# Expert tiles of 256 rows with the first layer's units in partitions

### What does this kernel compute?

```python
logits = (xf @ Wr + br) / TAU
top_val, top_idx = jax.lax.top_k(logits, 2)
top_w = jax.nn.softmax(top_val, axis=-1)
w = einsum('nke,nk->ne', one_hot(top_idx, 12), top_w)
h = einsum('nd,edh->enh', xf, We1) + be1[:, None, :]        # We1: 12 x 128 x 768
a, g = split(h, 2, axis=-1)
act = a * gelu(g)                                            # 384 units
yE = einsum('enh,ehd->end', act, We2) + be2[:, None, :]      # We2: 12 x 384 x 128
yr = einsum('end,ne->nd', yE, w)
```

### Which lines change?

A tile has 256 rows, and 43 tiles cover every split. In the first layer the expert's weights are the stationary operand, in six blocks of 128 units, and the 256 tokens are the columns, so that the activations come out with units in partitions, as the second layer needs them. The first layer's bias is a per-partition operand of the GELU and of VectorE's product, from a table `be1_col` that is built once, for all tiles, by small products with a one-hot matrix. The factor 64 of the scaled weights is taken out after the second layer. The registers are loaded for eight tiles at a time, and the tails that are zeroed have 256 rows.

```diff
+T_ROWS = 2 * P
+N_SLOT_TILES = 2 * TOKENS // T_ROWS + E - 1
+T_BLOCK = 8
+N_TABLE = N_SLOT_TILES + -N_SLOT_TILES % T_BLOCK
...
 # TensorE
+            pe.matmul(tile_ps[0:E, 0:N_TABLE], ones_f[0:1, 0:E], eid_m[:, :], start=True, stop=True).then_inc(eid_spread, 1)
+            pe.wait_ge(tile_hot_ready, 1)
+            for c in range(E_ROWS):
+                mm = pe.matmul(tile_ps[:, c * N_TABLE:(c + 1) * N_TABLE], be1_sb[:, c * P:(c + 1) * P], tile_hot[:, :],
+                               start=(c == 0), stop=(c == E_ROWS - 1), skip_group_check=True)
+            mm.then_inc(be1_done, 1)
...
-                pe.transpose(ex_ps[:, 0:P], xg[p][:, :], ident[:, :]).then_inc(xgT_done, 1)
+                for a in range(2):
+                    mm = pe.transpose(ex_ps[:, a * P:(a + 1) * P], xg[p][:, a, :], ident[:, :])
+                mm.then_inc(xgT_done, 1)
...
-                    pe.wait_ge(e_act_ready, i - 1)
-                    for c in range(3):
-                        mm = pe.transpose(et_ps[:, c * P:(c + 1) * P], e_act[p][:, c * P:(c + 1) * P], ident[:, :])
...
+                    e = expert_of(j - 2)
+                    pe.wait_ge(e_act_ready, 3 * (i - 1))
+                    if valid(i - 3, 0, N_SLOT_TILES):
+                        pe.wait_ge(e_y_ready, i - 2)
+                    pe.matmul(ey_ps[:, 0:2 * D].rearrange("q (a n) -> q a n", a=2), scale_row[:, :],
+                              bias3[:, ds(e * D + B2_AT, D)].unsqueeze(1).to_broadcast([P, 2, D]), start=True,
+                              stop=False, skip_group_check=True)
+                    for a in range(2):
+                        for c in range(3):
+                            mm = add(ey_ps[:, a * D:(a + 1) * D], e_act[p][:, c, a * P:(a + 1) * P],
+                                     we2_sb[:, ds(e * HR + c * D, D)])
+                    mm.then_inc(ey_done, 1)
...
-                    for half, ps in enumerate((eg_ps, ea_ps)):
-                        at = (1 - half) * HR
-                        for x_part, w_part in ((0, 0), (1, 0), (0, 1)):
-                            pe.matmul(ps[p][:, 0:HR], xg_t[p][:, x_part, :],
-                                      we1_p[:, ds(e * (2 * HR) + (at + w_part * W_LO), HR)],
-                                      start=(x_part == 0 and w_part == 0), stop=False)
-                        mm = pe.matmul(ps[p][:, 0:HR], scale_row[:, :], bias3[:, ds(e * (2 * HR) + (B1_AT + at), HR)],
-                                       start=False, stop=True)
+                    for units in ((HR, HR + P), (HR + 2 * P, 2 * P), (0, P)):
+                        ps = up_ps[p][(HR, HR + 2 * P, 0).index(units[0])]
+                        for n, at in enumerate(units):
+                            for x_part, w_part in ((0, 0), (1, 0), (0, 1)):
+                                mm = pe.matmul(ps[:, n * T_ROWS:(n + 1) * T_ROWS],
+                                               we1_p[:, ds(e * (2 * HR) + (at + w_part * W_LO), P)],
+                                               xg_t[p][:, x_part, :], start=(n == 0 and x_part == 0 and w_part == 0),
+                                               stop=False, skip_group_check=True)
                         mm.then_inc(up_done, 1)
...
+            with pe.Fori(1, N_TABLE // T_BLOCK - 1) as k:
+                pe.load(e_regs, eid[0:1, ds(k * T_BLOCK - 2, T_BLOCK + 2)])
+                for j in range(T_BLOCK):
+                    expert(k * T_BLOCK + j, j)
...
 # ScalarE
-                    act.activation(e_at[p][:, :], et_ps[:, 0:HR], ACT.Copy).then_inc(e_at_ready, 1)
...
-                    act.activation(e_gl[p][:, :], eg_ps[p][:, 0:HR], ACT.Gelu,
-                                   scale=1.0 / W_SCALE).then_inc(e_gelu, 1)
+                    for c, (n, at) in enumerate(gate_at):
+                        act.wait_ge(up_done, 3 * i + n + 1)
+                        act.activation(e_gl[p][:, c * T_ROWS:(c + 1) * T_ROWS], up_ps[p][n][:, at:at + T_ROWS], ACT.Gelu,
+                                       scale=1.0 / W_SCALE, bias=be1_col[:, 3 + c, ds(i, 1)]).then_inc(e_gelu, 1)
...
 # VectorE
-                    dve.scalar_tensor_tensor(e_act[p][:, :], ea_ps[p][:, 0:HR], 1.0 / W_SCALE, e_gl[p][:, :], ALU.mult,
-                                             ALU.mult).then_inc(e_act_ready, 1)
...
-                    dve.tensor_copy(e_y[p][:, :], ey_ps[p][:, 0:D]).then_inc(e_y_ready, 1)
+                    dve.tensor_scalar(e_y[p][:, :, :], ey_ps[:, 0:2 * D].rearrange("q (a n) -> q a n", a=2),
+                                      1.0 / W_SCALE, None, ALU.mult).then_inc(e_y_ready, 1)
...
+                    dve.wait_ge(up_done, 3 * i + 3)
+                    for c, (n, at) in enumerate(value_at):
+                        dve.wait_ge(e_gelu, 3 * i + c + 1)
+                        dve.scalar_tensor_tensor(e_act[p][:, c, :], up_ps[p][n][:, at:at + T_ROWS],
+                                                 be1_col[:, c, ds(i, 1)], e_gl[p][:, c * T_ROWS:(c + 1) * T_ROWS],
+                                                 ALU.add, ALU.mult).then_inc(e_act_ready, 1)
```

More of the change, by code:

```diff
@@ L40 @@
 MAGIC_H = 1536.0
[L43 to L48, removed]
+T_ROWS = 2 * P
+N_SLOT_TILES = 2 * TOKENS // T_ROWS + E - 1
+T_BLOCK = 8
+N_TABLE = N_SLOT_TILES + -N_SLOT_TILES % T_BLOCK
+REGION = TOKENS + T_ROWS
+N_ROWS = E * REGION + T_ROWS
+E_ROWS = 2 * HR // P
+FIRST_ROWS = E * E_ROWS
+B2_AT = 0
 BS1_AT = B2_AT + E * D
@@ L53 @@
 N_BIAS = BG_AT + 3 * P
-BIAS_ROWS = N_BIAS // P
+KEPT_ROWS = N_BIAS // P
+BIAS_ROWS = FIRST_ROWS + KEPT_ROWS
 BX_AT, RB_AT, BP_AT = N_BIAS, N_BIAS + P, N_BIAS + 2 * P
-ROWS = BIAS_ROWS + 3
+ROWS = KEPT_ROWS + 3
 W_SCALE = 64.0
@@ L81, in build @@
         slots_in = nc.dram_tensor("slots_in", (N_ROWS, D), F32, kind="Internal").ap()
-        slots_out = nc.dram_tensor("slots_out", (N_SLOT_TILES * P, D), F32, kind="Internal").ap()
+        slots_out = nc.dram_tensor("slots_out", (N_SLOT_TILES * T_ROWS, D), F32, kind="Internal").ap()
         head_w = sb("head_w", [P, P + E])
@@ L93, in build @@
         iota_t = sb("iota_t", [1, N_TABLE])
-        zeros = sb("zeros", [P, D])
+        zeros = sb("zeros", [P, 2, D])
         g_w = sb("g_w", [P, 2, 3, P])
@@ L199, in build @@
         pick_w = sb("pick_w", [P, 2, QUADS])
[L202 to L207, removed]
+        xg = [sb(f"xg{p}", [P, 2, D]) for p in range(2)]
+        xg_t = [sb(f"xg_t{p}", [P, 2, T_ROWS], F16) for p in range(2)]
+        e_gl = [sb(f"e_gl{p}", [P, 3 * T_ROWS]) for p in range(2)]
+        e_act = [sb(f"e_act{p}", [P, 3, T_ROWS]) for p in range(2)]
+        be1_sb = sb("be1_sb", [E, 2 * HR])
+        iota_p = sb("iota_p", [E, 1])
+        tile_hot = sb("tile_hot", [E, N_TABLE])
+        be1_col = sb("be1_col", [P, E_ROWS, N_TABLE])
+        e_y = [sb(f"e_y{p}", [P, 2, D]) for p in range(2)]
         w_stage = e_gl
@@ L318, in build @@
         e_act_ready = sem("e_act_ready")
-        eT_done = sem("eT_done")
-        e_at_ready = sem("e_at_ready")
+        eid_spread = sem("eid_spread")
+        tile_hot_ready = sem("tile_hot_ready")
+        be1_done = sem("be1_done")
+        be1_ready = sem("be1_ready")
         ey_done = sem("ey_done")
@@ L372, in build @@
         t_ps, a_ps, y_ps, l_ps = bank[4], bank[5], bank[6], bank[7]
-        ea_ps, eg_ps = bank[0:2], bank[2:4]
-        ex_ps, et_ps, ey_ps = bank[4], bank[5], bank[6:8]
+        up_ps = [bank[0:3], (bank[3], bank[5], bank[6])]
+        ex_ps, ey_ps, tile_ps = bank[4], bank[7], bank[7][:, P:512]
+        gate_at = ((0, 0), (0, T_ROWS), (1, 0))
+        value_at = ((2, 0), (2, T_ROWS), (1, T_ROWS))
         rank_at, count_at, wsum_at, spare_at = 0, 2 * E, 3 * E, 2 * P
@@ L396, in zero_tails @@
                 row = eng.snap(tails[e - lo], min_val=e * REGION, max_val=e * REGION + TOKENS)
-                eng.dma_start(slots_in[ds(row, P), :], zeros[:, :]).then_inc(zeroed, 16)
+                eng.dma_start(slots_in[ds(row, T_ROWS), :].rearrange("(q a) n -> q a n", a=2), zeros[:, :, :])\
+                   .then_inc(zeroed, 16)
         @block.sync
@@ L404, in _ @@
             sp.dma_start(xt_sb[:, 0:first], x_t[:, 0:first]).then_inc(gru_in, 16)
-            sp.dma_start(bias_in[0:BIAS_ROWS, :], bias).then_inc(bias_loaded, 16)
+            sp.dma_start(bias_in[0:KEPT_ROWS, :], bias[FIRST_ROWS:BIAS_ROWS, :]).then_inc(bias_loaded, 16)
             sp.dma_start(wp_sb[:, :], gru_wp).then_inc(gru_in, 16)
@@ L411, in _ @@
             sp.dma_start(head_w[:, P:P + E], wr).then_inc(ffn_in, 16)
-            sp.dma_start(br_row[:, :], bias[BR_AT // P:BR_AT // P + 1, 0:E].to_broadcast([P, E])).then_inc(ffn_in, 16)
+            sp.dma_start(br_row[:, :], bias[FIRST_ROWS + BR_AT // P:FIRST_ROWS + BR_AT // P + 1, 0:E]
+                         .to_broadcast([P, E])).then_inc(ffn_in, 16)
             for c in range(4):
-                sp.dma_start(bs1_col[:, c:c + 1], bias[BS1_AT // P + c:BS1_AT // P + c + 1, :].rearrange("r n -> n r"))\
-                  .then_inc(ffn_in, 16)
```

(131 more changed lines are left out.)

### What does the profiler show before the change?

One profiled execution on the slowest core, in us unless ns is written; L12 is line 12 of the kernel. 1 busy time (PEld: TensorE's weight loads), 2 busy tenths in 40 slices (PEclk: granted clock), 3 DMA queues, 4 the chain that ended last, 5 costly groups with the idle time before them and its releaser, 6 DMA issues.

```text
span 725.7 us, 20770 instructions
## 1 busy us (share of the span) xinstructions
PE 618.1 (85%) x5405; PEld 460.6 (63%) x5410; DVE 488.2 (67%) x2334; ACT 327.1 (45%) x1250; POOL 263.7 (36%) x589
## 2 busy tenths in 40 slices
PE   1899999999999999966999999999927787878943
PEld 1666666666666667644777777777726675657832
DVE  4678888888888887887444444444412389999886
ACT  0333333333333333322444444444402488888884
POOL 4145555555555554561000000000046666665121
PEclk9999999999999999986999999999965558787565
DMA  5910011111111111011111111111111112111000
GB/s 178 359 30 22 29 31 31 31 31 31 31 31 31 31 31 31 23 42 56 53 51 51 51 50 51 51 54 51 45 43 51 48 44 60 51 58 51 29 16 29
DMA packets 43392, 37.45 MB, mean 52 GB/s; under 512 B 7942, under 2 KB 39910, under 8 KB 42982
## 3 DMA queue, kind: packets, MB, share of 16 engines
q1 hardware_dynamic: 38400, 28.37, 12.7%
q0 software_dynamic: 4096, 8.40, 3.7%
q10 hardware_dynamic: 870, 0.40, 0.2%
HBM read 22.90 MB, written 12.06 MB: 48 GB/s over the span
## 4 chain that ended last, share of the span: by engine, by line
PE 58%; DVE 16%; issue 9%; POOL 6%; ACT 6%; DMA 2%; SPq 1%; DVEq 1%; ACTq 0%; POOLq 0%
PE bank L657 19%; PE bank L866 10%; PE bank L876 7%; PE bank L851 4%; PE bank L869 3%; POOL we_sb L590 3%; PE bank L669 2%; PE bank L645 2%; PE bank L950 2%; DVE s_act L1315 2%; ACT g_c L1021 2%; DVE g_e_p L1269 2%; PE bank L917 1%; DVE g_rh_p L1252 1%; DVE xt_sb L1577 1%
## 5 line engine op out<-in xcount | busy, mean ns | idle before, releaser
L590 POOL DMA_INDIRECT we_sb<-slots_out,slot x64 | 66.2, 1034 | 229.3 <-DMA slots_out<-e_y 204.0
L657 PE MATMUL bank<-bias,ones_b 128*128 128x256 bf16 (+1 forms) x434 | 104.3, 248 | 0.0
L866 PE MATMUL bank<-we_sb,xg_t 128*128 x450 | 99.2, 330 | 0.0
L1079 ACT ACTIVATE e_at<-bank 128x384 f32<-128x384 f32 x75 | 36.9, 491 | 103.6 <-PE bank L851 103.6
L572 POOL DMA_INDIRECT slots_in<-h_tok,sent x64 | 73.5, 1148 | 17.6 <-issue 17.1
L950 PEld LDWEIGHTS bank<-r_t,rwh_sb 128*128 128x128 f32 x254 | 58.7, 272 | 29.8 <-ACT r_t L1165 24.7
L950 PE MATMUL bank<-r_t,rwh_sb 128*128 128x32 f32 x254 | 61.9, 333 | 13.3 <-ACT r_t L1165 12.7
L1021 ACT ACTIVATE g_c<-bank 128x32 f32<-128x32 f32 x128 | 25.3, 198 | 100.9 <-PE bank L657 100.9
L540 POOL TENSOR_SCALAR hot_q<-iota_e,tix 128x12 f32<-128x12 f32 x64 | 20.8, 330 | 127.4 <-DVE tix L1308 127.4
L657 PEld LDWEIGHTS bank<-g_rh_p,w_prod 128*128 128x128 f16 x384 | 27.7, 98 | 58.6 <-DVE g_rh_p L1252 24.2
L1436 DVE TENSOR_TENSOR xg_t<-bank,xg_t 128x128 f16<-128x128 f32 x75 | 21.9, 291 | 62.7 <-ACT xg_t L1071 62.7
(11 more groups left out here) (212 smaller groups left out, 1614.6 us busy)
## 6 DMA issues: line engine op xcount, KB each, us to landing
xg<-slots_in SPq DMA_DIRECT2D x75, 64.0 KB, 1.7
slots_out<-e_y SPq DMA_DIRECT2D x75, 64.0 KB, 1.6
e_gl<-in_we SPq DMA_DIRECT2D x32, 144.0 KB, 2.2
we_sb<-in_we SPq DMA_DIRECT2D x1, 2304.0 KB, 19.6
res<-in_x_tok SPq DMA_DIRECT2D x1, 2048.0 KB, 13.0
res<-x SPq DMA_DIRECT2D x16, 128.0 KB, 2.0
out<-o_sb SPq DMA_DIRECT2D x32, 64.0 KB, 1.6
xt_sb<-in_x_t SPq DMA_DIRECT2D x1, 1792.0 KB, 8.3
```

The costliest lines, as they stand in the source:

```text
L590: pool.indirect_dma_start(out=y_got[:, k, 2 * m + p, :], out_offset=None, in_=slots_out, in_offset=bass.IndirectOffsetOnAxis(ap=slot[:, k, ...
L657: return pe.matmul(dst, w, v, start=False, stop=False, skip_group_check=True)
L866: pe.matmul(ps[p][:, 0:HR], xg_t[p][:, x_part, :], we1_p[:, ds(e * (2 * HR) + (at + w_part * W_LO), HR)], start=(x_part == 0 and w_part == ...
L1079: act.activation(e_at[p][:, :], et_ps[:, 0:HR], ACT.Copy).then_inc(e_at_ready, 1)
```

### How long did it take before?

| what | before |
|---|---|
| median of 3 runs | 728.78 us (726.75 to 729.26) |
| the profiled execution | 727.56 us |
| its span | 725.7 us |
| granted TensorE clock, mean | 0.891 |
| busy TensorE | 618.1 us, 85% |
| busy VectorE | 488.2 us, 67% |
| busy ScalarE | 327.1 us, 45% |
| busy GpSimd | 263.7 us, 36% |

### Did it help?

The edit saved 3.9% of the run time.

| what | before | after |
|---|---|---|
| median | 728.71 us (726.75 to 729.26) | 699.48 us (698.97 to 700.43) |
| ratio, 95% interval | | 0.9609 [0.9591, 0.9628] |
| span of the profiled execution | 725.7 us | 697.1 us |
| granted TensorE clock, mean | 0.891 | 0.876 |
| busy TensorE | 618.1 us | 594.4 us |

What follows compares the result with a forecast made beforehand. The prediction took TensorE to bound the expert stage: 29 to 30 us less from tiles, 3 less from loop turns, perhaps 1 more for tails and first load, in sum about 32 less; it forecast 696 us, range 688 to 716.

Steps and rivals of the forecast that it cites:

- TensorE bounds the stage; the new tile costs 3.62 us: Expert stage: TensorE sets the pace; 43 tiles of 256 rows at 3.62 us replace 75 at 2.47, 29 to 30 us less.
- A weight load of 98 ns hides behind a product of 256 columns: First layer on TensorE: each 98 ns weight load overlaps the product before it, so it fits under 0.109 us.
- VectorE and ScalarE stay below the tile's time: Expert tile: VectorE's five operations take at most 2.8 us, under the tile's 3.62; ScalarE has four operations.
- The table of biases is hidden, the doubled tails and first load cost 1 us: Before the expert tiles: bias table made while last scatters land; doubled zeroed tails and first load may cost 1 us.
- Fewer turns of the loop give 3 us: TensorE's expert loop: turns and register loads fall from about 18 to 5, 3 us less.
- The rival, that register-addressed weight loads can't be fed fast enough: First-layer products no faster than 0.163 us: 0.98 us more a tile, 42 in all, about 737 us; chance of slower 0.10.

### Why the prediction came out right, and where a step of it failed

The main cause of the 29.2 us is that TensorE sets the pace of the expert stage and a tile asks less of it for each row: 43 tiles at 3.63 us, 156.1, in place of 75 at 2.47, 185.3. That is 29.2 us, as much as the whole difference. The three transposes of the activations and the two bias products that went took 0.65 us of each tile of 128 rows, 49 us in 75 tiles; the padded rows, 11008 in place of 9600, take some 20 us back.

- **TensorE bounds the stage; the new tile costs 3.62 us.** Right: 3.63 to 3.64 measured, product by product. That this work sets the time was shown by putting it back. With one more product on each block of units in the new kernel it took 727.6 us, 28.1 more, and the stage grew by the same 28.1; with six unused transposes a tile 725.9 us, 26.4 more. Either alone gives nearly the whole gain back.
- **A weight load of 98 ns hides behind a product of 256 columns.** Right: the products follow each other at 0.109 us. The Trainium skill, "TensorE: Matmul & The Clock Gate", section "Back-to-back issue gap", puts the gap of an isolated product at full clock at N / 2.4 + 2.5 ns, an estimate of 109 ns for 256 columns; the products of this trace, which follow each other, agree. Its sustained figure for N = 128, about 81 ns, does not agree with the 0.056 us measured with fixed addresses, and the measurement decides.
- **VectorE and ScalarE stay below the tile's time.** Right: 2.28 and 1.80 us a tile.
- **The table of biases is hidden, the doubled tails and first load cost 1 us.** The first transpose came at 332.47 us after 332.49 before: nothing was lost, so the 1 us was not needed. It was close: ScalarE was free for the first tile at 333.04 us, 0.16 us before it could start on it, where the kernel before had 1.67 us to spare.
- **Fewer turns of the loop give 3 us.** This step failed. It took 0.22 us for every turn, before and after, and counted about 18 and 5. Measured were 16 turns of 0.44 us before and 5 of 1.34 to 1.65 us after, 7.0 against 7.5 us. What it left out is how long the load of the expert registers holds TensorE's sequencer, the part of the engine that carries out jumps and register instructions and hands the others on: 0.54 us for two registers before, which queued work hid, and 2.53 us for ten, of which 1.06 to 1.37 us show as idle time. That is as much as the 3.5 us by which the forecast of 696 us was low (its own terms add up to 31 to 32 us less, which is nearer to 697); the range was wide enough to take them. With registers loaded for four tiles at a time in place of eight, six in place of ten, the load took 1.47 us, a turn cost 0.59 us and the stage was 2.1 us shorter.
- **The rival, that register-addressed weight loads can't be fed fast enough.** It did not happen at 256 columns, but it is real, and it is why the tile had to grow. In the new layout with tiles of 128 rows the kernel took 755.1 us, 55.6 more than the change and 26.4 more than before. There a tile took 2.47 us, of which the arithmetic needs 1.89. With registers loaded for four tiles at a time it took 761.7 us, and with the addresses of the first layer's weights fixed as well 706.7 us, the tile falling to 1.90. So at 128 columns TensorE is short of instructions, not of weight loads: its sequencer has 20 instructions of its own in each tile, most of them 0.124 us apart, and that is the 2.47 us. At 256 columns it has about as many, 20 to 21, but the tile lasts 3.63 us, and the supply keeps ahead, by 1.3 to 1.4 us behind the first tile of a block.

A rival for the long turn is the fetching of instructions. The Trainium skill, "Runtime: NRT & Kernel Launch", section "Instruction fetch mechanics", says that a taken branch to a target outside the fetched window waits for a DMA of that page. The trace of the change shows no such wait: between 400 and 480 us no instruction was loaded by DMA, and the two turns there, at 425 and 455 us, left TensorE idle for 1.33 and 1.28 us like the others.

### What carries over to other kernels?

Where the chain of waits shows one engine alone, sum its instructions for each row of real work, padding included, and price the change by that; fewer tiles or fewer loop turns are no gain until the price of one is known in the new form. Before weights become the stationary operand at a register's address, ask whether each product lasts long enough for the next address to be computed: here 256 columns did and 128 did not. Registers loaded in large lots at a loop's turn can cost more than small lots loaded more often: here ten at once left TensorE idle, and two at a time in the middle of a block did not. A short idle of TensorE can cost more than its own length when the clock falls with it.

### What did the runs show of the hardware that was not expected?

- A load of expert numbers into TensorE's registers took 0.54 us for two, 1.47 us for six and 2.53 us for ten, about 0.25 us a register; the jump back of the loop took 0.21 to 0.22 us in these three kernels.
- Products with a register-addressed stationary operand came at 0.067 us each (18 in 1.20) in steady state at 128 columns, with waits marked issue and slower products elsewhere in the tile; with fixed addresses they came at 0.056 (18 in 1.00), and the wait remained only at the turns.
- With 128 rows in blocks of eight tiles a turn left TensorE idle for 3.2 us. The granted clock fell in it from 1.00 to 0.50, the level of 1.2 GHz; TensorE then worked without a pause, at 0.50 until 413 us, some 5 us, and at 1.00 from 414 us. After the 1.28 us turns of the change it stayed at 1.00.
- A slow stretch of the array let the instruction supply run ahead, by 1.27 us at 387.55 us: the tile behind it took 1.89 us in place of 2.47.
